# First edge stage: sums of vector pairs on VectorE, and another share of the pairs for GpSimd

### What does this kernel compute?

```python
agg = segment_sum(msg, row, num_segments=n)      # msg from the node at the other end
a0 = agg[:, :64]
a1 = agg[:, 64:].reshape(n, 32, 3)
u0 = (einsum('nu,nv,uvw->nw', xs, a0, Wu_ss) * INV64
      + einsum('nui,nvi,uvw->nw', xv, a1, Wu_vv) * (INV_SQRT3 * INV32))
u1 = (einsum('nu,nvi,uvw->nwi', xs, a1, Wu_sv) * INV_SQRT2048
      + einsum('nui,nv,uvw->nwi', xv, a0, Wu_vs) * INV_SQRT2048)
u0 = u0 + xs @ Lu_s * INV8
...
```

### What does the change do?

POOL makes 7 of the 16 scalar duos in place of 4, in 7 buffers in place of 4. The 12 vector duos become 8: POOL makes four of them, for component 2 alone, as before; DVE makes the other four, each as two products (components 0 and 1) and one addition, in one run of 12 instructions between `scale` and the first `weigh`. PE therefore contracts 24 duos for each group. POOL's scatters stand after each of its first three vector pairs.

```diff
--- before.py
+++ after.py
@@ -567,17 +567,18 @@
 
     NG = NT // TPG
     GE = TPG * P
-    SS, VV = "PPPPDDDDDDDDDDDD", "PDPPDPPDPPDP"
+    SS, VV = "PPPPPPPDDDDDDDDD", "DDPPPPDD"
     BOTH = SS + VV
     OF = {e: [q for q, x in enumerate(BOTH) if x == e] for e in "DP"}
     NS = {e: SS.count(e) for e in "DP"}
-    NB = {"D": 4, "P": 4}
+    NB = {"D": 4, "P": 7}
 
     LEAD = {"out": -1, "turn": 1, "msg": 1}
     OUT_AFTER = {2: 0, 4: 1, 7: 2, 9: 3}
     TURN_AFTER = {10: 0, 11: 1, 12: 2, 13: 3}
     MSG_AT, P1_USED_AT, P2_AT, ADD_AT = 1, 2, 3, 4
-    VV_AT = {0: (0, 1), 1: (2,), 2: (3, 4), 3: (5,), 4: (6, 7), 5: (8,), 6: (9, 10), 7: (11,)}
+    VV_AT = {a: (a,) for a in range(8)}
+    PART = {"D": (0, 1, 6, 7), "P": (2, 3, 4, 5)}
 
     RING = [("out", 0), ("out", 1), ("out", 2), ("out", 3), ("turn", 0), ("turn", 1), ("turn", 2), ("turn", 3), ("msg", 0)]
 
@@ -624,6 +625,7 @@
         x_s, a_s = sb("e0_x_s", [128, 4, GE]), sb("e0_a_s", [128, 8, GE])
         x_v, a_v = sb("e0_x_v", [128, 3, 2, GE]), sb("e0_a_v", [128, 3, 4, GE])
         duo = {e: [sb(f"e0_duo{e}{k}", [128, 2, GE]) for k in range(NB[e])] for e in "DP"}
+        second = sb("e0_second", [128, 2, GE])
         prod = [sb(f"e0_prod{k}", [128, 3, GE]) for k in range(3)]
         sums, uT_v = sb("e0_sums", [128, GE]), sb("e0_uT_v", [VD, GE])
         upd, total = sb("e0_upd", [P, TPG, D]), sb("e0_total", [P, TPG, X1W])
@@ -638,12 +640,12 @@
         gathered = [sem(f"e0_gathered{b}") for b in range(2)]
         (rows_loaded, attr_loaded, ends_copied, put_copied, vec_copied, ring_made, ring_freed, scaled, p1_made, p1_used,
          p2_made, msg_made, made_d, made_p, duo_summed, y_made, y_used, y_summed, u_copied, r_copied, same_made, added,
-         zeroed, agg_cleared, stored, scalar_spread, vector_spread) = (
+         zeroed, agg_cleared, stored, scalar_spread, vector_spread, parts_made) = (
             sem("e0_" + n) for n in (
                 "rows_loaded", "attr_loaded", "ends_copied", "put_copied", "vec_copied", "ring_made", "ring_freed", "scaled",
                 "p1_made", "p1_used", "p2_made", "msg_made", "made_d", "made_p", "duo_summed", "y_made", "y_used", "y_summed",
                 "u_copied", "r_copied", "same_made", "added", "zeroed", "agg_cleared", "stored",
-                "scalar_spread", "vector_spread"))
+                "scalar_spread", "vector_spread", "parts_made"))
         made = {"D": made_d, "P": made_p}
 
         def pipeline(eng, step):
@@ -815,7 +817,8 @@
                     if OF["P"][NS["P"]] == len(SS) + q:
                         pool.wait_ge(vector_spread, 288 * (c + 1))
                     out = duo_buffer(pool, c, len(SS) + q)
-                    i, k, m = q // 4, q % 4 // 2, q % 2
+                    n = PART["P"].index(q)
+                    i, k, m = 2, n // 2, n % 2
                     nc.gpsimd.tensor_tensor(out[:, :, :], bcast(x_v[:, i, k, :], 1, 2), a_v[:, i, 2 * m:2 * m + 2, :],
                                             ALU.mult).then_inc(made_p, 1)
 
@@ -848,8 +851,8 @@
                             if c:
                                 pairs_vector(*c, q)
                             j += 1
-                            if o and j in (2, 4, 6):
-                                scatter(*o, j // 2)
+                            if o and j < TPG:
+                                scatter(*o, j)
                     for q in range(len(SS)):
                         if n and SS[q] == "P":
                             pairs_scalar(*n, q)
@@ -879,9 +882,25 @@
                     if OF["D"][NS["D"]] == len(SS) + q:
                         dve.wait_ge(vector_spread, 288 * (c + 1))
                     out = duo_buffer(dve, c, len(SS) + q)
-                    i, k, m = q // 4, q % 4 // 2, q % 2
-                    nc.vector.tensor_tensor(out[:, :, :], bcast(x_v[:, i, k, :], 1, 2), a_v[:, i, 2 * m:2 * m + 2, :],
-                                            ALU.mult).then_inc(made_d, 1)
+                    n = PART["D"].index(q)
+                    k, m = n // 2, n % 2
+                    nc.vector.tensor_tensor(out[:, :, :], bcast(x_v[:, 0, k, :], 1, 2), a_v[:, 0, 2 * m:2 * m + 2, :],
+                                            ALU.mult).then_inc(parts_made, 1)
+
+                def pairs_second(c, b, q):
+
+                    n = PART["D"].index(q)
+                    k, m = n // 2, n % 2
+                    wait_for(dve, made_d, c * len(OF["D"]) + n + (NS["D"] if n else 0), MOST)
+                    nc.vector.tensor_tensor(second[:, :, :], bcast(x_v[:, 1, k, :], 1, 2), a_v[:, 1, 2 * m:2 * m + 2, :],
+                                            ALU.mult).then_inc(parts_made, 1)
+
+                def join_pairs(c, b, q):
+
+                    n = PART["D"].index(q)
+                    out = duo["D"][(NS["D"] + n) % NB["D"]]
+                    dve.wait_ge(parts_made, 8 * c + 2 * n + 2)
+                    nc.vector.tensor_tensor(out[:, :, :], out[:, :, :], second[:, :, :], ALU.add).then_inc(made_d, 1)
 
                 def scale(c, b):
 
@@ -916,10 +935,15 @@
                                 pairs_scalar(*c, q)
                     if n:
                         scale(*n)
+                    if c:
+                        pairs_vector(*c, PART["D"][0])
+                        pairs_second(*c, PART["D"][0])
+                        for k in range(1, 4):
+                            pairs_vector(*c, PART["D"][k])
+                            join_pairs(*c, PART["D"][k - 1])
+                            pairs_second(*c, PART["D"][k])
+                        join_pairs(*c, PART["D"][3])
                     for a in range(8):
-                        for q in VV_AT.get(a, ()):
-                            if c and VV[q] == "D":
-                                pairs_vector(*c, q)
                         if n and a == P1_USED_AT:
                             turn_message(*n)
                         if n and a == ADD_AT:
@@ -1011,7 +1035,7 @@
                         first = 2 * q
                     else:
                         v = q - len(SS)
-                        first = 32 + 4 * (v % 4 // 2) + 2 * (v % 2)
+                        first = 32 + 2 * PART[e].index(v)
                     for n in range(2):
                         half = slice(n * S0, (n + 1) * S0)
                         ins = nc.tensor.matmul(ps_u[half, 0:GE], T["w_pair"][:, first + n, :], x[:, n, :],
```

### What does the profiler show before the change?

How to read it: one execution, slowest core, us unless ns; L and a number is a source line. 1 busy time by engine, 2 the same in 40 slices (tenths; PEclk the granted TensorE clock), 3 DMA queues, 4 the chain that set the end, 5 groups by cost and what they waited for, 6 DMA issues and landing times. The chain is left out here.

```text
span 5362.2 us, 76910 instructions
## 1 busy us (share of the span) xinstructions
PE 4673.9 (87%) x23337; PEld 2128.6 (40%) x23337; DVE 3819.5 (71%) x6065; ACT 1496.6 (28%) x3216; POOL 3682.8 (69%) x2051
## 2 busy tenths in 40 slices
PE   4886899999999999999999999999957777786999
PEld 3664222222222222222222222222236767674665
DVE  4885787777777777887777877787834444444887
ACT  4553011111111111111111111111046666654775
POOL 1223777777777777777777777777647777774666
PEclk9777899999999999999999999999977777787999
DMA  6886766676766677666676667766624333436886
GB/s 193 291 292 197 179 172 172 171 171 169 169 172 169 171 170 173 171 169 172 171 171 172 172 169 173 170 170 166 147 51 62 60 63 61 63 47 221 308 309 227
DMA packets 620052, 897.80 MB, mean 167 GB/s; under 512 B 211382, under 2 KB 563297, under 8 KB 619966
## 3 DMA queue, kind: packets, MB, share of 16 engines
q1 hardware_dynamic: 402063, 809.96, 53.4%
q0 software_dynamic: 214400, 85.00, 11.1%
q10 hardware_dynamic: 3503, 1.79, 0.2%
HBM read 653.65 MB, written 241.31 MB: 167 GB/s over the span
## 5 line engine op out<-in xcount | busy, mean ns | idle before, releaser
L819 POOL TENSOR_TENSOR e_duoP<-e_x_v,e_a_v 128x1000 f32<-128x1000 f32 x400 | 1070.7, 2992 | 36.7 <-PE e_ps_u L1017 36.3
L1017 PE MATMUL e_ps_u<-e_duoD,t_w_pair 128*64 128x500 f32 x3200 | 823.5, 616 | 175.8 <-DVE e_duoD L883 172.0
L875 DVE TENSOR_TENSOR e_duoD<-e_x_s,e_a_s 128x1000 f32<-128x1000 f32 x600 | 704.2, 1215 | 163.2 <-PE e_ps_u L1017 155.1
L811 POOL TENSOR_TENSOR e_duoP<-e_x_s,e_a_s 128x1000 f32<-128x1000 f32 x200 | 469.9, 2350 | 426.0 <-PE e_ps_u L1017 383.1
L908 DVE TENSOR_TENSOR e_prod<-e_ps_y,e_a_v 128x1500 f32<-128x1500 f32 x400 | 683.4, 1709 | 94.3 <-PE e_ps_r L1072 90.9
L908 DVE TENSOR_TENSOR e_prod<-e_ps_y,e_x_v 128x1500 f32<-128x1500 f32 x400 | 681.6, 1704 | 0.0
L1017 PE MATMUL e_ps_u<-e_duoP,t_w_pair 128*64 128x500 f32 x2400 | 628.9, 617 | 16.6 <-POOL e_duoP L811 16.1
L834 POOL DMA_INDIRECT x<-e_total,e_put x200 | 462.4, 2312 | 240.2 <-DMA x<-e_total,e_put 113.0
L1061 PE MATMUL e_ps_y<-e_sT,t_w_vec 64*128 64x500 f32 x1600 | 459.2, 663 | 3.5 <-DVE e_prod L908 3.4
L1072 PE MATMUL e_ps_r<-e_prod,t_sum_x 128*32 128x500 f32 x2400 | 445.4, 634 | 9.3 <-DVE e_prod L908 9.3
L1072 PE MATMUL e_ps_r<-e_prod,t_sum_a 128*32 128x500 f32 x2400 | 415.5, 595 | 28.8 <-DVE e_prod L908 28.8
(11 more groups left out here) (200 smaller groups left out, 8117.3 us busy)
## 6 DMA issues: line engine op xcount, KB each, us to landing
e_a_v<-a_v SPq DMA_DIRECT2D x600, 250.0 KB
e_a_s<-a_s SPq DMA_DIRECT2D x400, 250.0 KB
e_x_v<-x_v SPq DMA_DIRECT2D x300, 250.0 KB
e_x_s<-x_s SPq DMA_DIRECT2D x200, 250.0 KB
n_pre<-agg SPq DMA_DIRECT2D x49, 768.0 KB, 6.6
n_odd<-agg_odd SPq DMA_DIRECT2D x49, 768.0 KB, 7.6
agg<-e_zero SPq DMA_DIRECT2D x200, 187.5 KB
agg_odd<-e_zero SPq DMA_DIRECT2D x200, 187.5 KB
```

The source lines that it names most:

```text
L811: nc.gpsimd.tensor_tensor(out[:, :, :], bcast(x_s[:, k, :], 1, 2), a_s[:, 2 * m:2 * m + 2, :], ALU.mult).then_inc(made_p, 1)
L819: nc.gpsimd.tensor_tensor(out[:, :, :], bcast(x_v[:, i, k, :], 1, 2), a_v[:, i, 2 * m:2 * m + 2, :], ALU.mult).then_inc(made_p, 1)
L875: nc.vector.tensor_tensor(out[:, :, :], bcast(x_s[:, k, :], 1, 2), a_s[:, 2 * m:2 * m + 2, :], ALU.mult).then_inc(made_d, 1)
L1017: ins = nc.tensor.matmul(ps_u[half, 0:GE], T["w_pair"][:, first + n, :], x[:, n, :], start=(q == 0), stop=(q == len(BOTH) - 1))
```

### What were the times without the change?

| | us |
|---|---|
| median of 3 runs | 5375.58 |
| lowest and highest run | 5362.09 and 5384.4 |
| the profiled execution | 5364.0 |
| its span | 5362.2 |
| PE busy | 4673.9 (87%) |
| DVE busy | 3819.5 (71%) |
| POOL busy | 3682.8 (69%) |
| ACT busy | 1496.6 (28%) |
| mean granted clock of PE | 0.908 |

### What did the forecast say?

The loop, about 65 us a group, was taken to close over DVE. Opening 23, run 19 and rounds 34 gave 76 us, or 73 with fewer collisions: about 8 us more, 390 us over 50 groups, so 5765 us (range 5520 to 5950).

### Did it help?

Change in run time: +12.9%.

The changed kernel takes 6072.82 us (median, 6065.43 to 6076.61) against 5379.46 us: 1.129 times the time before, with a 95% interval of 1.127 to 1.132. That is 693 us more, or 13.9 us for each of the 50 groups. The direction was as forecast; the time lies outside the range of 5520 to 5950 us.

A forecast was written before the change was run, and what follows sets the result against it.

The forecast's parts named there:

- the saving on TensorE: In the weighing rounds: four duos a group fewer on PE, about 3.5 us, taking the rounds from 38 to about 34 us.
- the distances would come some 4 us sooner: In the step's opening: vector spreads no longer wait for a late DVE pair, so the distances land some 4 us sooner.
- the scalar pairs that move from DVE to GpSimd: Ahead of DVE's wait for the distances: three scalar pairs leave DVE and bring nothing.
- the price of the twelve DVE instructions in a row: Between scalings and first weighing: 12 x 1.2 plus two or three collisions of about 2 us, 19 us added.
- the worst: Whole step at the worst of the estimated prices: 23 + 19 + 34 = 76 us.
- with fewer collisions: Whole step if DVE and POOL collide less: 73 us, about 8 us more than 65.
- a loop read as 65 us: Step before the change: about 65 us a group, from nine groups passing in 585 us.
- idles for most of the run: PE during DVE's run of 12: only two sets of weights and one duo to do, so it idles mostly.

### Why the forecast had the direction but not the size

The main cause of the 693 us: the change puts twelve DVE instructions in series into the loop that one group after the other passes, between the scalings and the first weighing. They take 22.5 us a group, 14.3 us of their own and about 8 us in which DVE waits for a GpSimd product to end. TensorE stands idle about 18 us a group for them (880.4 us over 50 groups, where it waited 9.3 us at the same place before). All that the change gives back is some 8 us: 4 in the opening of the step, before the scalings, and 3.5 to 4 in the rounds of weighing.

Two kernels bracket this. With GpSimd's vector pairs held back until DVE's run was over, and nothing else altered, the time fell from 6072.82 to 5604.65 us: the collisions were worth 9.4 us a group. With the second products and the additions left out, it fell to 5238.15 us, under the 5381.37 us of the kernel before that was timed beside it: the eight extra instructions with their collisions are 16.7 us a group, and without them the kernel gains 143 us, in the step read mostly through its shorter opening (20.7 us against 25.2).

Point by point:

- That the saving on TensorE is four contractions, some 3.5 us a group, was right: the rounds of weighing went from 39.2 to 35.4 us in one step of each kernel, with TensorE busy 33.7 of them. It is not paid in every arrangement: with the second products and the additions left out, and the same matmuls, the rounds took 38.0 us, 1.2 less than before.
- That the distances would come some 4 us sooner, because the next spreads no longer wait for a late vector pair on DVE, was right: the opening went from 24.6 us on average of five steps to 20.6 of four. With DVE's products set late into the rounds, the spreads went out 3 us before the step's end in place of 14 (6 before the change), and the wait for the distances came back, 9.75 us in one step.
- That the scalar pairs that move from DVE to GpSimd bring nothing was right: with GpSimd's old share of four and the rest as changed the kernel took 6081.76 us, against 6072.82.
- **The step that failed is the price of the twelve DVE instructions in a row: "12 x 1.2 plus two or three collisions of about 2 us, 19 us".** They measured 22.5 us. The instructions' own time was priced rightly, 14.3 us. The collisions were not: they are the other 8.2 us a group, with three meetings in the step read, and one can cost the whole GpSimd product. The DVE additions that met one took 4.25 and 4.23 us, which is 3.06 and 3.07 us of the product and 1.19 and 1.16 us of their own. A better size stood in the trace before: a DVE product beside GpSimd took 3.62 us there, 2.4 more than its own 1.18, and three of those make 14.3 + 3 x 2.4 = 21.5 us.
- The second failing step was to weaken the sum that followed. An opening with the scalings of 23, the run of 19 and rounds of 34 gave 76 us, which was called the worst, and the forecast rested on 73 "with fewer collisions" against a loop read as 65 us. The opening with the scalings measured 22.4, the run 22.5 and the rounds 35.4, with one or two microseconds of collisions on the scalings: 82 us on average of four steps, against 67 before. The trace after shows no fewer collisions: GpSimd starts its vector pairs in the very stretch where the run stands, 6.5 to 9.6 us apart, and three of the four fall into it. The two steps together make the miss: 3.5 us in the price of the run and 3 us in the weakening, some 325 us over 50 groups, where the forecast of 5765 us was 308 us short.
- That TensorE "idles for most of the run" was right, but it does not make the place the whole fault. With the same instructions put into rounds 0 to 3, and TensorE taking their duos only in rounds 4 to 7, the kernel still took 5943.83 us. From the scalings to the end of the step DVE was then busy 47.9 of 52.1 us, so DVE bounds that stretch; but 4.9 us of it were collisions with GpSimd again, and the opening grew from 20.6 to 26.5 us in the same way. These two, some 11 us, are about all that this kernel lost a group against the kernel before. How much of the loss is the amount of DVE work and how much its place is therefore not separated.

What stays open is how low this arithmetic could go with both cures at once, the place and no collisions; that was not tried.

On the collisions, the Trainium skill's page "SBUF — State Buffer", section "Who interferes with whom", says that a VectorE instruction with two SBUF inputs contends with a GpSimd instruction that reads SBUF. The trace agrees: 4.25 us is 3.06 + 1.19. The same section of the Trainium skill says that issue order decides which of the two is blocked. The recorded starts bear that out only in part. Where four GpSimd products held two DVE products (9.81 us and 11.81 us), GpSimd starts first, by 0.18 us. But the two additions that were held start 0.13 and 0.10 us ahead of the product that held each, and the GpSimd product that was held for four DVE instructions starts 0.73 us ahead of the first of them, beside a scaling that was still running. Starts on GpSimd are rough, so no run here settles what decides. The Trainium skill's section also states that a VectorE instruction with at most one SBUF input, outside its two-port modes, does not contend with GpSimd. The trace agrees: a weighing, which reads PSUM and SBUF, took 1.71 us at 2069.58 under a GpSimd product that ran from 2069.16 for 3.08 us.

### What carries over to other kernels?

Replacing four matmul sums by additions on another engine pays, by these runs, only if that engine has free time in the same stretch of the loop; cut the step at its waits, and add up each engine's work between two of them, before trading one for another. Price an instruction that can meet another engine's by that engine's whole instruction, and count the meetings from the order of issue, not as an average. Where the engine that collides has slack, one more wait on it can be the cheapest cure: here, with GpSimd's vector pairs held back until DVE's run was over, it returned 468 us of 6072.82.

### What did the runs show of the hardware that was not expected?

- Instructions without a gap can keep the other engine out for more than one of them. A GpSimd product took 7.41 us beside four DVE instructions run back to back (from 2046.05 to 2050.6), where others took about 3.1 us, and ended before the fifth did; four GpSimd products of 9.81 us in all made two DVE products take 11.81 us. It is not always so: the GpSimd product at 2054.95 got in behind a DVE product at 2053.71, and the addition that followed without a gap was held for it, 4.25 us.
- PE's granted clock in the stretch of the run was 0.67, against 1.00 in the opening. The first six matmul records behind the 18.04 us of idling took 1.89 us, at about the 1.2 GHz level, where six take 1.04 us later, at 2.4 GHz. This did not tell the two kernels apart in the rounds, whose granted clock is 0.93 in both: before the change a wait of 3.60 us already brought the slower matmuls, four records in 1.94 us against 1.06.
